# Two attention layers of a graph network: the edge stage and the node stage of each joined into one stage

**Profiler page.** How to read it: one execution, slowest core, us unless ns; L and a number is a source line. 1 busy time by engine, 2 the same in 40 slices (tenths; PEclk the granted TensorE clock), 3 DMA queues, 4 the chain that set the end, 5 groups by cost and what they waited for, 6 DMA issues and landing times. The chain is left out here.

```text
span 7244.7 us, 84380 instructions
## 1 busy us (share of the span) xinstructions
PE 4231.0 (58%) x18376; PEld 3172.2 (44%) x18376; DVE 6002.4 (83%) x18125; ACT 3589.7 (50%) x9626; POOL 3615.1 (50%) x3562
## 2 busy tenths in 40 slices
PE   6930006999993333338884332000799989999544
PEld 3510004777772222225553332000577768888322
DVE  7996766888878999989997888999899976666676
ACT  3614675777762333337772001434555544444788
POOL 6915776777753333335555663000587750000577
PEclk9965558999995555559996555555899999999655
DMA  9949898999975666659996665777688777777899
GB/s 307 407 164 214 296 312 272 310 313 311 313 268 197 222 219 221 222 194 342 342 342 223 218 219 195 252 252 251 144 137 138 137 154 258 255 260 256 271 317 306
DMA packets 1059910, 1816.88 MB, mean 251 GB/s; under 512 B 228984, under 2 KB 487788, under 8 KB 1059282
## 3 DMA queue, kind: packets, MB, share of 16 engines
q1 hardware_dynamic: 622802, 1070.73, 44.5%
q0 software_dynamic: 188864, 422.78, 23.3%
q10 hardware_dynamic: 247744, 318.00, 12.1%
HBM read 969.78 MB, written 892.60 MB: 257 GB/s over the span
## 5 line engine op out<-in xcount | busy, mean ns | idle before, releaser
L1519 POOL DMA_INDIRECT rows<-T,index_i x784 | 763.6, 974 | 780.4 <-DVE sums L1663 594.0
L920 ACT ACTIVATE xo<-z,shift,rsd 128x256 f32<-128x256 f32 x1568 | 844.4, 586 | 0.7 <-issue 0.2
L2039 POOL DMA_INDIRECT xt<-X,node_i x392 | 370.8, 946 | 949.8 <-POOLq L2109 826.2
L1536 PE MATMUL psE<-encs,attr 4*128 4x256 f32 x784 | 370.1, 649 | 629.4 <-DMA attr<-in_attr3T 627.6
L1787 POOL DMA_INDIRECT A<-comb,ai x392 | 618.9, 1579 | 181.2 <-ACT comb L1848 120.0
L904 ACT ACTIVATE sd<-mean_var,epsc 128x2 f32<-128x2 f32 x784 | 231.4, 295 | 771.5 <-DVE mean_var L899 769.6
L1802 PE MATMUL psH<-rbf,wf1s 20*128 20x256 f32 x784 | 222.5, 403 | 646.0 <-DMA rbf<-in_rbfT 646.0
L1536 PEld LDWEIGHTS psE<-encs,attr 4*128 4x128 f32 x784 | 244.0, 326 | 755.6 <-DMA attr<-in_attr3T 700.0
L892 DVE BATCH_NORM_STATS2 row_stats<-z 128x6 f32<-128x256 f32 x1568 | 564.5, 402 | 0.1
L1274 POOL DMA_INDIRECT xt<-X,turn_i x392 | 370.4, 945 | 252.1 <-DVE xb L1289 185.4
L1439 PE MATMUL psV<-w2s,xT 128*128 128x272 f32 x1568 | 407.1, 403 | 114.2 <-ACT tt L1375 114.2
(11 more groups left out here) (420 smaller groups left out, 13813.9 us busy)
## 6 DMA issues: line engine op xcount, KB each, us to landing
X<-xo ACTq DMA_DIRECT2D x588, 256.0 KB, 4.1
S<-sums SPq DMA_DIRECT2D x196, 544.0 KB, 2.9
st<-S SPq DMA_DIRECT2D x392, 272.0 KB
A<-wide_zero SPq DMA_DIRECT2D x196, 512.0 KB
S<-sums SPq DMA_DIRECT2D x392, 256.0 KB, 3.8
T<-tt ACTq DMA_DIRECT2D x196, 280.0 KB
rowsd<-T SPq DMA_DIRECT2D x98, 560.0 KB
T<-tt ACTq DMA_DIRECT2D x196, 272.0 KB
```

Source lines behind the costliest of these rows:

```text
L920: ins = e.activation(y[s][:, k, :], z[s][:, k, :], ACT.Identity, bias=shift[s][:, k, :], scale=rsd[s][:, k, :])
L1519: e.indirect_dma_start(rows[s][:, k, :], None, table, bass.IndirectOffsetOnAxis(ap=at_i[:, c:c + 1], axis=0))\
L1536: mm = e.matmul(psE[s % 2][:, k * EW:(k + 1) * EW], attr[s][:, k, :], weights[:], start=True, stop=True)
```

**Starting point.**

- median of 3 runs: 7247.36 us
- the profiled execution's own time: 7246.42 us
- its span: 7244.7 us
- VectorE (DVE) busy: 6002.4 us (83%)
- TensorE (PE) busy: 4231.0 us (58%)
- GpSimd (POOL) busy: 3615.1 us (50%)
- ScalarE (ACT) busy: 3589.7 us (50%)
- DMA, mean: 251 GB/s

**Task.**

```python
h = (x @ W.T).reshape(n, H, D)                       # layer 1
alpha = einsum('ehd,hd->eh', h[src], a_src) + einsum('ehd,hd->eh', h[dst], a_dst)
enc = relu(edge_attr @ edge_W.T + edge_b).reshape(-1, H, D)
alpha = leaky_relu(alpha + sum(enc * h[dst], axis=-1), 0.2)
attn = exp(alpha - segment_max(alpha, dst)[dst]) / segment_sum(...)[dst]
out = segment_sum(h[src] * attn[..., None], dst) + bias
x = layernorm(x + out)
# layer 2: e = leaky_relu(eh[src] + edge_attr @ (W_e . attn_e) + et[dst]), then the same softmax and sum
```

**Patch.**

`attention_edges` and `layer_nodes` of one layer become `attention_nodes`, one pipeline of 98 tiles of four columns whose steps run at lags of 0 to 5 tiles. The sums are divided by their weights and joined with the residual while they are in SBUF; S is still stored, for the block that mends runs across partitions, but the node part no longer loads it back. The mending block now carries its rows through the norm and, in layer 1, the product itself. In layer 1 the owners' rows come by an indirect gather per column, in place of the load in order, the masking on ScalarE and the carrying on VectorE. Bias and residual are put into PSUM by matmuls (bias in bf16 pieces against ones, residual against the identity), in place of an addition on VectorE. Several PSUM buffers become single (psE in layer 1, psRes, psX), and in layer 1 the softmax denominators and the carry move from PSUM to SBUF.

```diff
+        tail_i, start_e = sb("tail_i", [P, 1], I32), sb("start_e", [P, 1], I32)
+        fix_t, first_f = sb("fix_t", [P, 1], I32), sb("first_f", [P, 1])
...
             link(e.tensor_tensor_scan(carried_r[:], same[:], dst_f[:], 0.0, ALU.mult, ALU.add))
+            link(e.tensor_copy(dst_i[:], carried_r[:]))
...
-        def layer_nodes(layer):
...
-                        def add_bias(i, s):
-                            hold(e, *done(taken, i, s))
-                            e.tensor_tensor(xb[s][:], xt[s][:], bias[:].rearrange("p (g d) -> p g d", g=1).to_broadcast([P, G, D]), ALU.add)\
-                                .then_inc(signal(st_["biased"], s), 1)
...
-        def attention_edges(layer):
...
-                        def spread_rows(i, s):
-                            hold(e, *done(cut, i, s))
-                            for k in range(G):
-                                c = (i * NS + s) * G + k
-                                last = rowsd[s][:, k - 1, :] if k else rowsd[(s - 1) % NS][:, G - 1, :] if i + s else head[:]
-                                ins = e.scalar_tensor_tensor(rowsd[s][:, k, :], last, notfirst[:, c:c + 1], rowsd[s][:, k, :], ALU.mult, ALU.add)
-                                if k < G - 1:
-                                    ins.then_inc(csteps, 1)
-                                    e.wait_ge(csteps, (i * NS + s) * (G - 1) + k + 1)
-                            ins.then_inc(signal(spread_, s), 1)
...
+        def attention_nodes(layer):
+
+            table, at_i = (T1, index_i[:, 1, :]) if layer == 1 else (T2, index_i[:, 2, :])
+            xin, xout = (X1, X2) if layer == 1 else (X2, X3)
+            W = table.shape[1]
+            B = (B1, B2)[layer - 1]
             with ExitStack() as ctx:
-                G, NS = 2, 4
+                G, NR, NZ, NX, NT = QA, 4, 3, 3, 2
+                N = C // G
...
+                psE = [bank(f"psE{j}", max(G * EW, 512)) for j in range(1 if layer == 1 else 2)]
+                NE = len(psE)
+                psRes = bank("psRes", G * D)
+                if layer == 1:
+                    psX, psV = bank("psX", 512), [bank(f"psV{j}", 512) for j in range(2)]
...
+                ENC, SCORE, ADD, NODE, SHIFT, TABLE = 0, 1, 2, 3, 4, 5
+
+                def every(stages):
+                    for t in range(N + max(lag for _, lag in stages)):
+                        for stage, lag in stages:
+                            if 0 <= t - lag < N:
+                                stage(t - lag)
+
...
+                        def keep_sums(t):
+                            hold(e, *ran(summed, t))
+                            hold(e, *ran(maxed, t))
+                            e.dma_start(nodes(S)[:, cols_of(t), :], sums[t % NR][:]).then_inc(arrival(kept, t), 16)
+
+                        def clear(t):
+                            e.dma_start(nodes(A[2])[:, cols_of(t), :], blank[:]).then_inc(emptied, 16)
...
+                        def gather(t):
+                            hold(e, *ran(summed, t - NR))
+                            for k in range(G):
+                                e.indirect_dma_start(rows[t % NR][:, k, :], None, table, bass.IndirectOffsetOnAxis(ap=at_i[:, column(t, k)], axis=0))\
+                                    .then_inc(arrival(gathered, t), 16)
+
+                        def gather_owners(t):
+                            hold(e, *ran(scored, t - NX))
+                            for k in range(G):
+                                e.indirect_dma_start(rowsd[t % NX][:, k, :], None, T1, bass.IndirectOffsetOnAxis(ap=dst_i[:, column(t, k)], axis=0))\
+                                    .then_inc(arrival(owners, t), 16)
+
+                        def take(t):
+                            hold(e, *ran(residual, t - NX))
+                            for k in range(G):
+                                e.indirect_dma_start(xt[t % NX][:, k, :], None, xin, bass.IndirectOffsetOnAxis(ap=turn_i[:, column(t, k)], axis=0))\
+                                    .then_inc(arrival(taken, t), 16)
+
+                        if layer == 1:
+                            every([(gather, 0), (gather_owners, 0), (take, 1)])
+                        else:
...
+                        def encode(t):
+                            hold(e, *came(attred, t))
+                            hold(e, *ran(encoding, t - NE))
+                            for k in range(G):
+                                mm = e.matmul(psE[t % NE][:, k * EW:(k + 1) * EW], attr[t % NX][:, k, :], weights[:], start=True, stop=True)
+                            mm.then_inc(signal(encoded, 0), 1)
+
+                        def add_residual(t):
+                            hold(e, *came(taken, t))
+                            hold(e, *ran(joined, t - 1))
+                            for half in range(HALVES):
+                                at = slice(half * 512, (half + 1) * 512)
+                                e.matmul(psRes[:, at].rearrange("p (g d) -> p g d", g=2), ones3[:], b3s[:, B:B + 1, :].to_broadcast([3, 2, D]),
+                                         start=True, stop=False)
+                                mm = e.matmul(psRes[:, at].rearrange("p (g d) -> p g d", g=2), ident[:], xt[t % NX][:, half * 2:half * 2 + 2, :],
+                                              start=False, stop=True)
+                            mm.then_inc(signal(residual, 0), 1)
+
+                        def turn_x(t):
+                            hold(e, *ran(normed, t))
+                            for half in range(HALVES):
+                                hold(e, copied, t * HALVES + half)
+                                for g in range(2):
+                                    for m in range(K):
+                                        mm = e.transpose(psX[:, (g * K + m) * P:(g * K + m + 1) * P], xo[t % NZ][:, half * 2 + g, m * P:(m + 1) * P], ident[:])
+                                mm.then_inc(turned, 1)
+
+                        def tabulate(t):
+                            hold(e, copied, (t + 1) * HALVES)
+                            for k in range(G):
+                                hold(e, evened, t * G + k - 1)
+                                for m in range(K):
+                                    mm = e.matmul(psV[k % 2][:, 0:DW], xT[t % NT][:, k, m * P:(m + 1) * P], w2s[:, m, :], start=m == 0, stop=m == K - 1)
+                                mm.then_inc(tabled, 1)
+
+                        if layer == 1:
+                            every([(tabulate, TABLE), (encode, ENC), (add_residual, NODE), (turn_x, SHIFT)])
+                        else:
+                            every([(encode, ENC), (add_residual, NODE)])
+
+                    @block.scalar
...
+                        def rectify(t):
+                            hold(e, *ran(encoded, t))
+                            for half in range(HALVES):
+                                part = psE[t % NE][:, half * 512:(half + 1) * 512]
+                                ins = e.activation(part, part, ACT.Relu)
+                            ins.then_inc(signal(rectified, 0), 1)
+
...
+                        def apply(t):
+                            hold(e, *came(stored, t - NZ))
+                            if layer == 1:
+                                hold(e, turned, (t - NZ + 1) * HALVES)
+                            ln_apply(e, *divmod(t, NZ), normed)
...
+                        root = lambda t: ln_root(e, *divmod(t, NZ))
+                        e.wait_ge(started, 1)
+                        if layer == 1:
+                            every([(exponentials, ADD), (keep_max, ADD), (tabled_rows, TABLE), (store_table, TABLE), (apply, SHIFT), (store, SHIFT),
+                                   (rectify, ENC), (copy_turned, SHIFT), (root, NODE)])
+                        else:
+                            every([(exponentials, ADD), (keep_max, ADD), (apply, SHIFT), (store, SHIFT), (root, NODE)])
...
+                        def combine(t):
+                            hold(e, *ran(summed, t))
+                            e.tensor_scalar(den[t % 2], by_head(sums[t % NR][:, :, 0:VW])[:, :, :, HD], 1e-10, None, ALU.max).then_inc(signal(combined, 0), 1)
+
+                        def invert_weights(t):
+                            hold(e, *ran(combined, t))
+                            e.reciprocal(den[t % 2], den[t % 2]).then_inc(signal(weighed, 0), 1)
+
+                        def cut_weights(t):
+                            hold(e, *ran(weighed, t))
+                            own = islast[:, cols_of(t)].rearrange("p (g h) -> p g h", h=1).to_broadcast([P, G, H])
+                            e.tensor_tensor(den[t % 2], den[t % 2], own, ALU.mult).then_inc(signal(cut, 0), 1)
+
+                        def mix(t):
+                            hold(e, *ran(cut, t))
+                            hold(e, *ran(normed, t - NZ))
```

(214 more changed lines are left out.)

362 lines of the change are left out of this document (78 added, 284 removed).

**After the run.** New time over old: 0.959, so faster.

The changed kernel takes 6950.48 us (median of 4 runs, 6937.73 to 6964.4) against 7247.41 us before: 297 us less, a ratio of 0.959 with a 95% interval of 0.9579 to 0.9602. The forecast was 6985 us, in a range of 6900 to 7110.

What follows compares the result with a forecast made beforehand. GpSimd's gathers were to bound layer 1 and VectorE layer 2; gains of about 100 and 175 us, some 275 us together, gave 6972 us, placed at 6985 us for waits on single PSUM buffers, range 6900 to 7110 us.

Steps and rivals of the forecast that it cites:

- GpSimd becomes the bound of layer 1: Layer 1's joined stage: 1176 gathers at 1.287 us make 1513 us, about 1583 us with start, drain and mending; gain about 100 us.
- VectorE's saving is mostly lost in layer 1: Layer 1: VectorE gives up 333 us of carrying and addition, but the stage gains only about 100 us, a third.
- The gain of layer 2: Layer 2, still bound by VectorE: from about 1236 us to about 1060 us, a gain of some 175 us.
- 50 us for start, drain and mending: Layer 2: start, drain and a longer mending block raise the stage from about 1010 to about 1060 us.
- the term of some 50 us: Layer 2: half as many small VectorE instructions and fewer waits for encoded attributes save some 50 us.
- A little higher, for waits on the single PSUM buffers: Whole kernel: waits on single PSUM buffers move the likeliest time from 6972 to 6985 us.
- The strongest way to a slower kernel: Layer 1: TensorE staying at the 0.50 clock would make the stage about 1800 us, the kernel some 7260 us; slower overall: 0.07.
- DMA stays under its limit: Layer 1's joined stage: DMA does not become the bound, since the stage moves less than the two before it together.

**Why the prediction was right, and where its terms missed.**

The main cause of the measured 297 us: layer 2, bound by VectorE before and after, got 198 us shorter because VectorE lost work; layer 1 got only 95 us shorter, though VectorE lost 340 us there, because the look-up of owner rows made GpSimd the bound. It issues 1176 gathers without a pause, at 1.281 us each. When the residual rows were read in order by another queue (rows other than the kernel needs, but as many bytes), so that 784 gathers were left, the stage fell by 156 us and the kernel to 6799.75 us; when the residual gathers were cut to a quarter of their bytes, the time did not move (6955.83 us).

- **That GpSimd becomes the bound of layer 1 was right, and its size came out partly by luck.** The forecast took 1.287 us a gather from the node stage of layer 0, as a stage in which nothing holds the gathers: 1513 us of gathers and 70 us for start, drain and mending, a gain of 100 us. Measured were 1506 us (2195.0 to 3700.7 us) and 80 us, a gain of 95 us. But the price was not that of undisturbed gathers: in both stages the median gather took 0.95 us and the mean one 0.98 us, as VectorE lengthened some of them (below). The two means agree because VectorE happened to lengthen the gathers of both stages alike; with undisturbed gathers of 0.95 us and 0.30 us between two, 1176 of them would take 1470 us, an estimate.
- **That VectorE's saving is mostly lost in layer 1 was right, and it went further than forecast.** When the owners' rows were again loaded in order and carried along their runs by VectorE, with all else joined, the kernel took 6925.05 us, 25 us less than with the look-up, and layer 1 1555 us. Joining the stages and the residual in PSUM made the whole gain; the look-up gave part of it back.
- **The gain of layer 2 was put too low**: 175 us, measured 198. The forecast took off 133 us for the addition and some 50 us for fewer small instructions and shorter waits; its 50 us for start, drain and mending did no more than replace the 48 us that had stood outside the two stretches before (1236 - 1188). With bias and residual put back on VectorE, layer 2 took 104 us more (98 wide instructions, where the old addition had 196 narrow ones), so taking them off made about half of the gain. The other 94 us belong to the joining, and the term of some 50 us was the one that was too small. Over the whole layer, VectorE went from 3752 instructions to 2878, its busy time fell by 155 us and its idle time by 41 us (117 to 76).
- **"A little higher, for waits on the single PSUM buffers" was wrong here.** VectorE did wait for the residual in its single buffer psRes, 44.8 us in 1300 of layer 1, but behind the gathers that cost nothing. Nor was it the single buffer that made it wait: TensorE, which fills it, never waited there for VectorE to empty it, and did wait for ScalarE's copies out of other PSUM buffers, 132.5 us for one of two buffers (psV) and 67.7 us for a single one (psX). The wait for psRes began to count only with the residual gathers gone: 1.2 us a tile, and the stage stopped at 13.8 us a tile where VectorE's work alone is 12.1 (1052 us busy for 87 tiles).
- **The strongest way to a slower kernel did not come about.** It needed TensorE at the 0.50 clock in layer 1. The granted clock of the joined stage was 0.80, a mean between the levels of 1.2 and 2.4 GHz, and the encoding matmul, 629 ns at the 0.50 clock before, had a median of 374 ns. TensorE was busy 1229 of 1586 us, and before 370 of 1002 us at 0.50 in the edge stage. The forecast's sum for it was off as well: a stage of 1800 us, 116 us longer than the two before, with the 175 us gained in layer 2 makes some 7190 us and not 7260, still below the 7247 us before.
- **"DMA stays under its limit" was right**: its share was 0.73, and with fewer gathers the stage ran faster at 0.84.

Left open is how the 94 us of joining in layer 2 split between fewer, wider instructions and shorter waits; that was not tried apart.

**What to carry to other kernels.**

Price every engine of a joined stage by the tile before the work is moved: the saving on the engine that was the bound counts only down to the next engine's total. A row gather is priced by its number, here 1.28 us for 128 rows whether they have 256 or 1024 bytes, so a look-up pays only while GpSimd has that time to spare. Where it has not, and the rows are needed in the order in which they lie, as the owners' rows of layer 1 were, a plain load in order on another queue is the first thing to try. A wait that a trace shows on an engine that is not the bound names a candidate for the next bound, but not its price: VectorE's wait for the residual was 0.5 us a tile while it was hidden, and 1.2 us when it counted.

**What the runs showed of the hardware.**

A gather on GpSimd that begins while VectorE runs a long instruction whose two operands both lie in SBUF is held: it ends some 0.8 us after that instruction, where an undisturbed one takes 0.95 us in all. With bias and residual added by VectorE from SBUF, a gather that began inside the 1.23 us addition took 1.92 us. The changed kernel shows it at the start of layer 2, inside a multiplication (timeline):

```profile
3792.78 0.95 POOL L1337 DMA_INDIRECT rows<-T,index_i  x1 [0.30 <-issue]
3793.57 3.43 DVE L1481 TENSOR_TENSOR own_t<-own_t,islast 128x3136 f32<-128x3136 f32 x1 [7.93 <-DMA own_t<-ET]
3794.03 3.78 POOL L1337 DMA_INDIRECT rows<-T,index_i  x1 [0.31 <-issue]
...
3798.12 0.95 POOL L1337 DMA_INDIRECT rows<-T,index_i  x1 [0.30 <-issue]
```

The multiplication ends at 3797.00 us, and the gather 0.81 us later. The Trainium skill, page "SBUF — State Buffer", section "Who interferes with whom", says that a VectorE instruction with two SBUF inputs contends with a GpSimd instruction that reads SBUF; the trace agrees if the gather's reading of its index list is such a reading, which these runs do not show apart.

The changed kernel moved carry and denominators (`small`) of layer 1 from PSUM to SBUF and left them in PSUM in layer 2, so the same instruction, the multiplication of the sums by the inverse denominators, can be compared in both. First layer 1, then layer 2:

```profile
2595.95 1.23 DVE L1572 TENSOR_TENSOR z<-sums,small 128x1024 f32<-128x1024 f32 x1
2596.60 1.40 POOL L1343 DMA_INDIRECT rowsd<-T,dst_i  x1 [0.30 <-issue]
...
4009.10 1.22 DVE L1572 TENSOR_TENSOR z<-sums,small 128x1024 f32<-128x1024 f32 x1
4009.23 0.95 POOL L1337 DMA_INDIRECT rows<-T,index_i  x1 [5.39 <-DVE sums L1552]
```

In layer 1 (2300 to 3600 us) 103 gathers begin inside this instruction and 50 of them take over 1 us, up to 2.0 us; the others begin in its first 0.05 us or near its end. In layer 2 (3780 to 4760 us) 93 begin inside it and none takes over 1 us. The gathers of layer 1 that took over 1 us took 31 us in all beyond 0.95 us each, which is an estimate of what the stage lost by this; in the stretch from 2300 to 3600 us 22 of 29 such us fell into this multiplication, so the move to SBUF accounts for most of it. A kernel without the move was not run.

Joining the stages also brings the exponential and the square root into one loop, and ScalarE loads a table for each of them in almost every tile, where the kernel before had 4 such loads in the four stages (groups of after, 2188 to 4830 us):

```profile
L1414 ACT ACT_TABLE_LOAD x194 | 248.9, 1283 | 34.8 <-DVE diff L1533 31.4
L910 ACT ACT_TABLE_LOAD x194 | 248.9, 1283 | 38.9 <-ACT xo L926 37.2
```

That is 498 us of ScalarE, in stages where it is not the bound; as TensorE waits for ScalarE's copies in layer 1, these loads may come to count once the gathers are fewer, which was not tried. The Trainium skill, page "ScalarE: Activation LUTs", section "What ACT_TABLE_LOAD costs", gives about 1283 ns for a load, and the trace agrees.
